# Weight quantisation of a gated cross-attention and FP8 feed-forward layer: the subtraction of the rounding steps moved from GpSimd into TensorE's PSUM accumulation, with a six-place ring of rows

**Trace summary.** One profiled execution on the slowest core, in us unless ns is written; L12 is line 12 of the kernel. 1 busy time (PEld: TensorE's weight loads), 2 busy tenths in 40 slices (PEclk: granted clock), 3 DMA queues, 4 the chain that ended last, 5 costly groups with the idle time before them and its releaser, 6 DMA issues.

```text
span 179.4 us, 3030 instructions; the slowest of 8 cores (172.4 to 179.4 us)
## 1 busy us (share of the span) xinstructions
PE 117.8 (66%) x812; PEld 78.2 (44%) x812; DVE 142.6 (79%) x264; ACT 83.1 (46%) x134; POOL 92.8 (52%) x60
## 2 busy tenths in 40 slices
PE   4428999004589425959636867669983989634792
PEld 4416883003355304726424445543432943433362
DVE  1365889602999269999995999999699999999953
ACT  0036522500866607455461856959325825655110
POOL 2085223460297716945958696485317029957500
PEclk9957999655857995586955799995799699999579
DMA  3888589797789950316305500000004600000003
GB/s 80 185 263 243 180 127 261 156 182 228 170 170 160 316 231 2 119 33 246 119 0 208 234 2 2 4 0 0 0 0 137 251 0 0 0 0 4 4 0 117
DMA packets 9706, 19.88 MB, mean 111 GB/s; under 512 B 1470, under 2 KB 4952, under 8 KB 9305
## 3 DMA queue, kind: packets, MB, share of 16 engines
q1 hardware_dynamic: 7545, 13.00, 28.1%
q0 software_dynamic: 1584, 5.77, 10.5%
q10 hardware_dynamic: 560, 0.92, 2.2%
HBM read 17.57 MB, written 2.11 MB: 110 GB/s over the span
## 4 chain that ended last, share of the span: by engine, by line
PE 23%; issue 21%; DMA 19%; DVE 17%; POOL 11%; ACT 4%; SPq 3%; DVEq 1%; POOLq 0%; ACTq 0%
POOL w_q L481 7%; DMA gu_rows<-in_w_gu,idx_sb 6%; DMA k_scratch<-pT 5%; DMA q_stack<-q_scratch 5%; PE ps L1192 4%; DMA idx_sb<-in_down_idx 4%; PE ps L1214 3%; PE ps L1025 3%; DVE negmax L814 3%; PE ps L1095 2%; DVE w_amax L698 2%; DVE gu_rows L720 2%; PE ps L1016 2%; SPq L404 2%; POOL h L489 2%
## 5 line engine op out<-in xcount | busy, mean ns | idle before, releaser
L814 DVE TENSOR_REDUCE negmax<-ps 128x2 bf16<-128x512 f32 x32 | 21.5, 681 | 11.4 <-PE ps L1067 11.4
L1067 PE MATMUL ps<-k_stack,q_stack 96*128 96x256 bf16 x64 | 15.3, 333 | 18.5 <-DMA q_stack<-q_scratch 11.8
L613 ACT ACTIVATE pT<-ps 128x512 f32<-128x512 f32 x32 | 18.9, 597 | 13.1 <-PE ps L1081 12.8
L481 POOL TENSOR_TENSOR w_q<-gu_rows,w_step 128x1024 bf16<-128x1024 f32 x7 | 17.7, 2529 | 13.1 <-DVE gu_rows L720 13.1
L1079 PE MATMUL ps<-q_stack,k_stack 96*128 96x256 bf16 x64 | 20.2, 329 | 2.3 <-ACT pT L613 2.3
L1016 PE MATMUL ps<-ident_bf,w_q 128*128 128x128 bf16 x132 | 12.0, 242 | 13.4 <-POOL w_q L481 8.1
L1081 PE MATMUL ps<-ident_bf,negmax 128*128 128x128 bf16 x128 | 20.3, 255 | 0.0
L457 POOL DMA_INDIRECT gu_rows<-in_w_gu,idx_sb x11 | 11.3, 1031 | 13.0 <-DMA idx_sb<-in_down_idx 7.2
L698 DVE TENSOR_REDUCE w_amax<-gu_rows 128x2 f32<-128x1024 f32 x11 | 13.3, 1212 | 5.1 <-DMA gu_rows<-in_w_gu,idx_sb 5.0
L1016 PEld LDWEIGHTS ps<-ident_bf,w_q 128*128 128x128 bf16 x132 | 9.3, 108 | 17.8 <-issue 17.5
L1081 PEld LDWEIGHTS ps<-ident_bf,negmax 128*128 128x128 bf16 x128 | 15.0, 117 | 3.0
(11 more groups left out here) (127 smaller groups left out, 277.9 us busy)
## 6 DMA issues: line engine op xcount, KB each, us to landing
k_stack<-k_scratch SPq DMA_DIRECT2D x12, 128.0 KB, 3.8
q_stack<-q_scratch SPq DMA_DIRECT2D x12, 128.0 KB, 7.0
d_rows<-in_w_down SPq DMA_DIRECT2D x2, 704.0 KB
rope_space<-in_w_down SPq DMA_DIRECT2D x2, 704.0 KB, 4.7
wq_sb<-in_wq SPq DMA_DIRECT2D x1, 1024.0 KB
wout_sb<-in_wout SPq DMA_DIRECT2D x1, 1024.0 KB, 12.9
k_scratch<-pT SPq DMA_DIRECT2D x6, 128.0 KB, 6.1
q_scratch<-pT SPq DMA_DIRECT2D x6, 128.0 KB, 3.5
```

The lines of the kernel that those rows point to most:

```text
L481: nc.gpsimd.tensor_tensor(unit_cols(u, w_q), unit_rows(u).rearrange("p w d -> p (w d)"), unit_steps(u), ALU.subtract).then_inc(w_quant, 1)
L613: nc.scalar.activation(pT[:, head % (2 * QUAD)], ps[:, T_BANK + head % 2].rearrange("p (k n) -> p k n", n=N), ACT.Exp, scale=HD ** -0.5).t ...
L814: nc.vector.tensor_reduce(negmax[:, s % QUAD], ps[:, S_BANK + s % 2].rearrange("p (t n) -> p t n", n=N), AX.X, ALU.max, negate=True).then_ ...
L1067: mm = nc.tensor.matmul(ps[:, S_BANK + head % 2, t * N:(t + 1) * N], stack["q"][0:ROWS, head, t * P:(t + 1) * P], stack["k"][0:ROWS, head, ...
```

**Starting point.**

| | value |
|---|---|
| median of 3 runs | 179.68 us (179.15 to 180.78) |
| span of the profiled execution, slowest core | 179.4 us (cores 172.4 to 179.4) |
| time of the three runs | 180.78, 179.15, 179.68 us |

**Reference program.**

```python
x = x + tanh(g_xattn) * attention(layernorm(x), ctx)      # 32 heads of 16, 256 queries and 256 keys, rotary, fp32
x = x + tanh(g_ffn) * ffn(layernorm(x))

def _qlinear(qx, scale_x, scale, W, idx, out_idx=None):   # w_gate, w_up: 1408 x 512, w_down: 512 x 1408
    Wr = W[:, idx]
    w_scale = jnp.max(jnp.abs(Wr), axis=1, keepdims=True) / FP8_MAX
    qw = _fp8(Wr / w_scale)                               # float8_e4m3fn, one scale per row
    y = qx * scale_x @ (qw * w_scale).T * scale
```

**Change tried.** ScalarE writes plain |row| as bf16, with no scale, so it needs only the row and not its maximum; one instruction covers both halves of a unit. VectorE multiplies by the factor and applies the floor in one bf16 operation per half, for all units. The sum stays on VectorE, per piece of at most four blocks for "gu" and four, four and three for "d". GpSimd subtracts nothing and floors nothing for the weights: TensorE transposes the fp32 sum into PSUM and adds, in the same accumulation, the bf16 steps times a negated identity. A piece fills one 2 KB PSUM bank in fp32, and two banks alternate; the attention's turned values move to the second half of the values' bank for that. The ring of gathered rows has six places, the steps four buffers. All 15 units now have their slots within the head loop. The values product comes last in its step.

```diff
-UNITS = ["gu"] * 7 + ["d"] + ["gu"] * 2 + ["d"] + ["gu"] * 2 + ["d"] * 2
+UNITS = ["gu"] * 8 + ["d"] + ["gu"] * 2 + ["d"] + ["gu"] + ["d"] * 2
-GU_RING = 4
-TURN_BLOCKS = 5
-PIECES = {"gu": [(0, 2 * DK)], "d": [(0, TURN_BLOCKS), (TURN_BLOCKS, IK - TURN_BLOCKS)]}
+GU_RING = 6
+STEP_RING = 4
+PIECES = {"gu": [(0, 4), (4, 4)], "d": [(0, 4), (4, 4), (8, 3)]}
...
-MAX_AT = [-8, -5, 0, 3, 6, 8, 10, 13, 17, 20, 22, 26, 28, 32, 39]
-STEP_AT = [-6, 2, 2, 8, 10, 14, 16, 10, 22, 21, 27, 22, 35, 37, 41]
-SUM_AT = [-5, 2, 4, 8, 10, 14, 17, 18, 22, 23, 29, 32, 36, 39, 42]
-TURN_AT = [1, 7, 9, 11, 16, 19, 20, 22, 25, 28, 33, 36, 36, 50, 52]
-POOL_FLOORS = [2, 4, 5, 7, 9, 11]
+MAX_AT = [-8, -5, 0, 2, 4, 6, 8, 10, 12, 14, 17, 19, 21, 24, 26]
+ABS_AT = [-7, -4, 1, 3, 5, 7, 9, 11, 13, 15, 18, 20, 22, 25, 27]
+FLOOR_AT = [-5, 0, 3, 5, 7, 9, 11, 13, 15, 17, 20, 22, 24, 27, 29]
+SUM_AT = [-4, 0, 3, 5, 7, 9, 11, 13, 15, 17, 20, 22, 24, 27, 29]
+TURN_AT = [0, 2, 5, 7, 9, 11, 13, 15, 17, 19, 22, 24, 26, 29, 31]
+BY_POOL = ()
+GATHER_BEHIND = 2
-DOWN_HEADS = (3, 16, 21, 21)
+DOWN_HEADS = (2, 9, 15, 18)
-VALUES, O_COPY, O_TURN, O_NORM, A_TURN, A_COPY, OUT = 6, 7, 8, 10, 11, 11, 12
+VALUES, O_COPY, O_TURN, O_NORM, A_TURN, A_COPY, OUT = 6, 7, 8, 9, 10, 10, 12
...
-        w_step = sb("w_step", [P, 2, I])
-        w_q = sb("w_q", [P, 2, I], BF16)
+        w_step = sb("w_step", [P, STEP_RING, I], BF16)
...
 # GpSimd
-                    pool.wait_ge(w_quant, UNIT_OF["gu", n - GU_RING] + 1)
+                    pool.wait_ge(w_turned, PIECES_BEFORE[UNIT_OF["gu", n - GU_RING] + 1])
-                nc.gpsimd.tensor_tensor(unit_cols(u, w_q), unit_rows(u).rearrange("p w d -> p (w d)"), unit_steps(u),
-                                        ALU.subtract).then_inc(w_quant, 1)
-                nc.gpsimd.tensor_scalar(step, step, STEP_FLOOR, None, ALU.max).then_inc(w_floored_pool, 1)
 # ScalarE
-                    done = nc.scalar.activation(step[:, w * cols:(w + 1) * cols], rows[:, w, :], ACT.Abs, scale=unit_numbers(u, w_shifted)[:, w:w + 1])
+                nc.scalar.activation(unit_steps(u), flat_rows(u), ACT.Abs).then_inc(w_abs, 1)
 # VectorE
-                nc.vector.tensor_scalar(step, step, STEP_FLOOR, None, ALU.max).then_inc(w_floored, 1)
+                    nc.vector.tensor_scalar(half, half, shifted[:, w:w + 1], STEP_FLOOR, ALU.mult, ALU.max).then_inc(w_floored, 1)
+                for n in range(len(PIECES[UNITS[u]])):
+                    nc.vector.scalar_tensor_tensor(out=rows[:, cols], in0=rows[:, cols], scalar=unit_numbers(u, w_factor)[:, w:w + 1], in1=step[:, cols],
+                                                   op0=ALU.mult, op1=ALU.add).then_inc(w_summed, 1)
 # TensorE
-                    mm = nc.tensor.transpose(ps[:, turn_bank(u, n)].bitcast(BF16)[:, b * P:(b + 1) * P], q[:, (b0 + b) * P:(b0 + b + 1) * P], ident_bf[:])
+                    nc.tensor.matmul(turned, rows[:, src], ident[:], start=True, stop=False, is_transpose=True)
+                    mm = nc.tensor.matmul(turned, step[:, src], minus_bf[:], start=False, stop=True)
...
-                k = quad_at(s, VALUES)
-                if k is not None:
-                    values(k)
...
                 weights(s)
+                k = quad_at(s, VALUES)
+                if k is not None:
+                    values(k)
```

More of the change, by code:

```diff
@@ L116 @@
 WARMING, WARMING_H, WARMING_T, WARMING_TURN = 12, 14, 9, 3
+T_PIECES = [(0, 5), (5, IK - 5)]
 CHUNKS = [(lo, min(512, I - lo)) for lo in range(0, I, 512)]
@@ L130, in pieces_at, with floors_before, scaled_before, summed_before @@
 def pieces_at(s):
-    return [(u, n) for u, kind in enumerate(UNITS) for n in range(len(PIECES[kind])) if TURN_AT[u] + n == s]
+    return [(u, n) for u, kind in enumerate(UNITS) for n in range(len(PIECES[kind])) if TURN_AT[u] + n // 2 == s]
+def floors_before(u):
+    return sum(2 if kind == "gu" else 1 for kind in UNITS[:u])
+def scaled_before(u):
+    return sum(2 if kind == "gu" else 1 for v, kind in enumerate(UNITS[:u]) if v in BY_POOL)
+def summed_before(u, by_pool):
+    return sum(len(PIECES[kind]) for v, kind in enumerate(UNITS[:u]) if (v in BY_POOL) == by_pool)
 def quad_at(s, lag):
@@ L171, in flamingo_layer @@
         ident_bf = sb("ident_bf", [P, P], BF16)
+        minus_bf = sb("minus_bf", [P, P], BF16)
         tables = sb("tables", [P, 2, N])
@@ L240, in flamingo_layer @@
         ps = ctx.enter_context(nc.psum_tensor("ps", [P, 8, 512], F32))
-        S_BANK, T_BANK, O_BANK, W_BANK, J_BANK, Y_BANK = 0, 2, 4, 5, 6, 7
+        S_BANK, T_BANK, O_BANK, Y_BANK = 0, 2, 4, 7
+        W_BANKS = (5, 6)
         OUT_BANKS = (Y_BANK, S_BANK)
[L244 to L248, removed]
+        X_BANKS = V_BANKS = W_BANKS
+        H_BANKS = (6, Y_BANK)
         SCALES_BANK = T_BANK
         WARM_BANK = T_BANK + 1
-        TT_BANKS = (J_BANK, S_BANK)
+        TT_BANKS = (6, S_BANK)
         RESULT_BANKS = (Y_BANK, S_BANK + 1, T_BANK)
@@ L280, in flamingo_layer @@
         out_full, x2_set = sem("out_full"), sem("x2_set")
-        w_max, w_inverted, w_scaled, w_abs, w_floored = (sem("w_" + n) for n in ("max", "inverted", "scaled", "abs", "floored"))
-        w_floored_pool = sem("w_floored_pool")
-        w_summed, w_quant, w_turned, w_copied = sem("w_summed"), sem("w_quant"), sem("w_turned"), sem("w_copied")
+        w_max, w_inverted, w_factored, w_abs, w_floored, w_scaled = (sem("w_" + n) for n in ("max", "inverted", "factored", "abs", "floored", "scaled"))
+        w_summed, w_summed_pool, w_turned, w_copied = sem("w_summed"), sem("w_summed_pool"), sem("w_turned"), sem("w_copied")
         scales_set, scales_turned, scales_copied, scales_saved = (sem("scales_" + n) for n in ("set", "turned", "copied", "saved"))
@@ L300, in turn_bank @@
         def turn_bank(u, n):
-            return TAIL_BANKS[u][n] if u in TAIL_BANKS else W_BANK
+            return W_BANKS[(PIECES_BEFORE[u] + n) % 2]
         def unit_rows(u):
@@ L314, in unit_numbers, with flat_rows, piece_cols, wait_summed @@
             return of[:, 2 * IK + ORDER[u]:2 * IK + ORDER[u] + 1]
-        def unit_cols(u, buffer):
-            return buffer[:, u % 2, 0:2 * D if UNITS[u] == "gu" else I]
         def unit_steps(u):
[L322 to L331, removed]
+            return w_step[:, u % STEP_RING, 0:2 * D if UNITS[u] == "gu" else I]
+        def flat_rows(u):
+            return unit_rows(u).rearrange("p w d -> p (w d)")
+        def piece_cols(u, n):
+            b0, blocks = PIECES[UNITS[u]][n]
+            return slice(b0 * P, (b0 + blocks) * P)
+        def wait_summed(eng, u, n):
+            eng.wait_ge(w_summed_pool if u in BY_POOL else w_summed, summed_before(u, u in BY_POOL) + n + 1)
         def wait_rows(eng, u):
@@ L339, in wait_rows @@
                 eng.wait_ge(d_in[n], 16)
-        PIECE_COLS = (slice(0, TURN_BLOCKS * P), slice(TURN_BLOCKS * P, I))
+        PIECE_COLS = (slice(0, T_PIECES[1][0] * P), slice(T_PIECES[1][0] * P, I))
         LN_STEPS = 8
@@ L446, in _ @@
             nc.gpsimd.memset(ident_bf[:], 0.0).then_inc(consts, 1)
-            pool.wait_ge(consts, 2)
-            for m in (ident, ident_bf):
-                nc.gpsimd.affine_select(out=m[:], in_=m[:], compare_op=ALU.not_equal, fill=1.0, base=0,
+            nc.gpsimd.memset(minus_bf[:], 0.0).then_inc(consts, 1)
+            pool.wait_ge(consts, 3)
+            for m, value in ((ident, 1.0), (ident_bf, 1.0), (minus_bf, -1.0)):
+                nc.gpsimd.affine_select(out=m[:], in_=m[:], compare_op=ALU.not_equal, fill=value, base=0,
                                         pattern=[[-1, P]], channel_multiplier=1).then_inc(consts, 1)
@@ L474, in _, with scale_rows, sum_rows @@
             nc.gpsimd.memset(ones[:], 1.0).then_inc(ones_set, 1)
[L476 to L480, removed]
-                nc.gpsimd.tensor_tensor(unit_cols(u, w_q), unit_rows(u).rearrange("p w d -> p (w d)"), unit_steps(u),
-                                        ALU.subtract).then_inc(w_quant, 1)
-                if UNITS[u] == "gu" and ORDER[u] + GU_RING < IK:
-                    gather(ORDER[u] + GU_RING)
-            def floor_steps(u):
-                pool.wait_ge(w_abs, u + 1)
-                step = unit_steps(u)
-                nc.gpsimd.tensor_scalar(step, step, STEP_FLOOR, None, ALU.max).then_inc(w_floored_pool, 1)
+            def scale_rows(u):
+                pool.wait_ge(w_factored, 2 * u + 2)
+                pool.wait_ge(w_abs, u + 1)
+                rows = unit_rows(u)
+                for w in range(rows.shape[1]):
+                    nc.gpsimd.tensor_scalar(rows[:, w, :], rows[:, w, :], unit_numbers(u, w_factor)[:, w:w + 1], 1.0, ALU.mult, ALU.mult).then_inc(w_scaled, 1)
+            def sum_rows(u):
+                pool.wait_ge(w_floored, floors_before(u + 1))
+                pool.wait_ge(w_scaled, scaled_before(u + 1))
+                rows, step = flat_rows(u), unit_steps(u)
+                for n in range(len(PIECES[UNITS[u]])):
+                    cols = piece_cols(u, n)
```

(113 more changed lines are left out.)

21 lines of the change are left out of this document (5 added, 16 removed).

**Outcome.** New time over old: 1.036, so slower.

The kernel took 186.18 us (185.37 to 188.05, 4 runs) against 179.42 us for the kernel before on the same chip (179.05 to 180.78, 4 runs): a ratio of 1.036, 95% interval 1.028 to 1.043. It is slower; 172.5 us (165 to 182) had been predicted.

A forecast was written before the change was run, and what follows sets the result against it. VectorE was taken to limit the late head loop. From 179.7 us, 5 off the loop, 1 for a later start and 4 off behind it gave 171.7; with 1 us of waits, 172.5 us was predicted, range 165 to 182.

The forecast's parts named there:

- I count the loop 5 us shorter: Head loop: with GpSimd's load gone and the last units moved in, it was to take 5 us less.
- 14 saved, 9 moved in: VectorE in the loop: sums give back about 10 us, floors fall from 10 to 6; last units add about 9.
- tight slots: Head loop: floor and sum in one step, turned two steps on, were to cost 1 us of waits.
- 22 halves give back about 10 us of VectorE: VectorE's sums in the loop: without GpSimd's subtractions and floors beside them, about 0.6 us per half, about 10 us in all.
- All of them then cost about 6 us: VectorE's bf16 floors, GpSimd's six included: about 6 us against 10, a 512-column one estimated at 0.25 us.
- The longer ring: Gathered weight rows: more places should remove the wait of 5.0 us for a gathered tile.
- The start of the loop: Before head 0: two gathers issued earlier share the queues with the head stacks, so a 1 us later start.
- 2 us back: After the loop: no weight work left between output projection, layer norm and products, 2 us less.
- 2 us more: After the loop: last copy and GpSimd's last subtraction ahead of the token pieces go, a further 2 us saved.
- The strongest way to the other side: Head loop: TensorE limits at the low granted clock, logits late, 0.3 us more per head, 184 us; slower given 0.23.
- the 20 us forecast: TensorE in the loop: fp32 transposes of 132 blocks beside the bf16 pass, some 20 us more work.

**Why the prediction was wrong.**

The main cause of the slowdown from 179.4 to 186.2 us is a wait for PSUM banks that the change made. A turned piece is now fp32 and fills a bank, a "d" unit (128 rows of the down weights) has three pieces, and two banks alternate; the third piece comes one head step after the first and needs the bank whose copy ScalarE makes in that same step, behind the exponential of a head whose exponents TensorE has just finished, and behind an absolute row. TensorE then waits up to 2.6 us with the next logits behind it, 9.6 us in all in the profiled core (4.0 us in the loop before), and VectorE waits for those logits: it idles 10.5 us from head 24 to the last exponential, where it had idled 0.5. With the pieces one per head step and all work kept, the kernel took 176.3 us instead of 186.2; with the slots kept and a third bank, 178.0 us. Each cure takes away more than the 6.8 us of slowdown, and both kernels are faster than the 180.4 to 180.6 us before. The loop itself is not cured in full: from head 0 to the end of the last exponential it took 77.8 us before, 89.6 after the change, 80.1 with one piece per step and 81.9 with the third bank.

"I count the loop 5 us shorter": this step failed. From head 0 to the end of the last exponential the loop went 11.7 us up, from 77.8 to 89.6 us. The prediction summed VectorE's work and took that sum for the loop, because VectorE had been busy 19.66 us of 20 in a late stretch. After the change it was busy 17.0 us of 29.7 from head 24 on. The step failed twice. Of the miss of 16.7 us, 9.5 us are the round trip, by the kernel with one piece per step. And VectorE's own work in the loop, which the sum had 5 us lower (14 saved, 9 moved in), rose by 3.4 us, from 69.6 to 73.0 us (medians of the cores); with one piece per step, too, the loop was 2.3 us longer than before and not 5 shorter. The sum also did not ask, for each new buffer of the diff, who frees it and in which order. The 1 us set aside for "tight slots" is where the 9.5 us belonged.

"22 halves give back about 10 us of VectorE": mis-sized. The sums went from 31.8 us (15.9 + 8.1 + 4.4 + 3.4) to 24.5 us (16.5 + 2.8 + 2.8 + 1.2 + 1.2), 7.3 us. A sum alone takes 0.75 us and not the 0.6 us expected: the 0.54 and 0.67 us were read from the chain of waits, which shows only that part of an instruction that lies on the chain. The mean of 1138 ns hid a median of 746. That GpSimd's load caused the slow ones is borne out: over the eight cores of the kernel before, the 87 sums of 512 columns clear of GpSimd's subtractions and floors took 734 to 753 ns, and every longer one, up to 3245 ns, lay beside some; not each one beside was long, as the shortest took 732. When the subtractions were put back on tiles that nothing else uses in the loop, the one sum that met one took 2.32 us. The Trainium skill (SBUF — State Buffer, "Who interferes with whom") states that VectorE in a two-port mode, or with two SBUF inputs against a GpSimd instruction that reads SBUF, shares a port pair with GpSimd, which one holds for its whole instruction while the other blocks. The trace agrees for a floor that took 2.53 us beside a subtraction and 0.68 us alone and ended 0.56 us after it. The Trainium skill's page states too that reductions do not contend, and the trace agrees: the row maxima of 1024 columns took 1210 ns beside GpSimd's work and 1215 ns clear of it.

"All of them then cost about 6 us": the bf16 floors cost 9.2 us (354 and 584 ns each) against 10.4 us before; at 512 columns a floor was 0.35 us and not 0.25. So VectorE saved 8.5 us in sums and floors over the whole kernel where 14 were counted. It had more to do early: by the slots, 12 instead of 10 units are summed before head 24, in the same 62 us.

The longer ring: VectorE's wait of 5.0 us for a gathered tile is gone. The start of the loop, expected 1 us later, did not move (42.6 and 42.5 us).

"2 us back" and "2 us more" behind the loop: right in kind, small in size. From the last exponential to the last result 53.9 us became 47.5, 6.4 us for the 4 forecast.

The strongest way to the other side was put at 184 us, TensorE the limit at the low clock. The time is near by luck, for the mechanism is another. With the fp32 passes left out, 42 us less busy time in the blocks, the kernel took 186.8 us; with one piece per step, the second pass was worth 0.8 us at most (175.5 without it in two runs, 176.3 with it). The blocks' busy time grew by 45 us (12.0 to 57.1), more than the 20 us forecast: 29.6 us are the fp32 passes, and the bf16 pass, counted at its old 12.0 us, took 27.5. But the granted clock rose with it, from 0.81 and 0.82 to 0.91 and 0.90 by die, the rest of TensorE's work took less time, and its whole busy time grew by 8.3 us only (117.8 to 126.1).

The Trainium skill (PSUM — Partial Sum Buffer, "The four PSUM rules") states that one matmul output stays within one bank, and that 512 fp32 columns are one bank. A piece of four blocks of 128 fp32 columns is just that. The trace agrees: one bf16 copy of 1024 columns per gate/up unit before, two copies of 512 fp32 columns after.

**What to carry to other kernels.**

When a change makes an intermediate wider, recount the buffers in pieces and follow, for each piece, the engine that frees its place, in program order, back to the engine that waits; a piece that needs a place freed in its own step closes a loop through both engines, whatever their busy shares say. Place such pieces so that the copy lies a step back, or give them one more place: either was worth 8 to 10 us of 186 here. Sum the busiest engine's work inside the stage again for the new slots before counting on a shorter stage: what leaves an instruction may come back as more units in the same stage. Take an instruction's length from its minimum and median in the trace, not from a mean, and not from a piece of the chain of waits.

**What was not expected of the hardware.**

Leaving out 42 us of TensorE's busy time in the blocks left the kernel at 186.8 us against 186.2, with the granted clock down from about 0.91 to about 0.80: in this kernel the extra passes raised the clock for everything beside them. The same bf16 pass over a block was busy 0.09 us in the kernel before, 0.11 us alone in the changed kernel (at the lower clock) and 0.21 us behind an fp32 transpose; why stays open. GpSimd's subtractions slow VectorE by where they fall: with 15 of them on a core, nearly all beside maxima, VectorE's sums kept their 750 ns, and the one sum that met one took 2.32 us.
